# SiLU split between ScalarE and VectorE, row scatter, patch embeddings and TensorE's loop boundary moved in a fused transformer kernel

### Which function is being tuned?

```python
h = concatenate([cls_tok, tok_embed(x)])              # patches @ W.T + b + pos_emb
h = h + ttt_attention(layernorm(h))                   # 8 heads, one inner gradient step
h = h + silu(cos_sum @ proj_cos_w.T + sin_sum @ proj_sin_w.T)   # 64 sines and cosines of h / wavelength
h = h + causal_attention(layernorm(h))                # one head of 64, then layernorm * gamma + beta
t = layernorm(h4 + softmax_attention(h4)) * g + b     # 8 heads of 16, where h4 = layernorm(h)
h = h + gate(t) * expert[argmax(gate(t))](t)          # 8 experts, 128 -> 512 -> 128, gelu
```

### What does the change do?

ScalarE evaluates Tanh in place of Silu, on a projection whose weights are halved, and VectorE forms (tanh + 1) times the projection. The last block's residual gets a tile of its own, which GpSimd copies into `rows` at tick 20, and the scatter of `rows` moves from tick 9 to tick 15. The embedding that stood between the first two score groups moves behind the scores, each embedding goes one place later in `fill`, and the fourth, which stood in tick 1 of the next body, is now issued at the end of this one; GpSimd's fourth packing moves with it, ahead of layer norm 5. Four VectorE steps of the sines move from ticks 21, 23, 25, 27 to 19, 20, 22, 24. TensorE's loop body now begins at tick 14. A bias row shares a buffer to make room.

```diff
+SCATTER_TICK = 15
+TURN_TICK = 14
-STEP_TICKS = (1, 4, 8, 9, 12, 13, 17, 18, 21, 23, 25, 27)
+STEP_TICKS = (1, 4, 8, 9, 12, 13, 17, 18, 19, 20, 22, 24)
...
-        h3_tok = rows[:, :, D:2 * D]
+        h3_tok = sb("h3_tok", [TT, NT, D])
...
             def trig_end(c):
-                need(pool, t_act, TRIG_ACT, "silu", c)
+                need(pool, n_dve, NORM_DVE, "silu", c)
...
-                if tick == 14:
+                if tick == 15:
                     need(pool, b_pe, BACK_PE, "x4T", c)
...
+                if tick == 20:
+                    need_routed(pool, c)
+                    take_waits(pool, pool_waited)
+                    nc.gpsimd.tensor_copy(rows[:, :, D:2 * D], h3_tok[:, :, :]).then_inc(b_pool, 1)
-            def route(tick, c):
-                if tick == 9:
+            def route(tick, c, at):
+                if tick == at:
                     need(pool, r_dve, ROUTE_DVE, "run", c)
+                    take_waits(pool, pool_waited)
+                    need(pool, b_pool, BACK_POOL, "h3copy", c)
...
-                    if tick == 0 and fronts:
-                        pack(3, i + 1)
...
                 if embeds:
                     pack(2, i + 2)
+                    pack(3, i + 2)
+                if backs:
+                    ln(r_dve, ROUTE_DVE, "5", EPS, i - 1, r_pool, ROUTE_POOL)
                 for k in end_steps.values():
                     step(k)
-                if backs:
-                    ln(r_dve, ROUTE_DVE, "5", EPS, i - 1, r_pool, ROUTE_POOL)
...
-            v.tensor_copy(proj_w[:, :], bk[:, 0, 256:384]).then_inc(su_dve, 1)
+            v.tensor_scalar(proj_w[:, :], bk[:, 0, 256:384], 0.5, None, ALU.mult).then_inc(su_dve, 1)
...
-                    need_routed(dve, c)
+                    need(dve, b_pool, BACK_POOL, "h3copy", c - 1)
                     for t in range(NT):
                         i = v.scalar_tensor_tensor(out=h3_tok[:, t], in0=z_tok[:, t], scalar=rstd["y"][:, t:t + 1],
                                                    in1=hb3_tok[:, t], op0=ALU.mult, op1=ALU.add)
...
+            def silu(c):
+                need(dve, t_act, TRIG_ACT, "tanh", c)
+                flat = silu_tok[:, :, :].rearrange("p t d -> p (t d)")
+                v.scalar_tensor_tensor(out=flat, in0=flat, scalar=1.0, in1=acc_flat[0:TT, 0:NT * D], op0=ALU.add,
+                                       op1=ALU.mult).then_inc(n_dve, 1)
...
                     if trigs and g == 0:
+                        silu(i)
+                    if trigs and g == 1:
                         norm_stats(i)
...
                 a.activation(silu_tok[:, :, :].rearrange("p t d -> p (t d)"), acc_flat[0:TT, 0:NT * D],
-                             ACT.Silu).then_inc(t_act, 1)
+                             ACT.Tanh).then_inc(t_act, 1)
...
                     scores(1, i, c)
-                    if i == 0:
-                        fill(1)
...
-                fill(2)
+                fill(1)
...
                 transposed(on_tok, bk_flat).then_inc(b_pe, 1)
-                fill(3)
+                fill(2)
...
                 i.then_inc(b_pe, 1)
+                fill(3)
+                fill(4)
...
-                for tick in range(TICKS):
-                    if fronts and tick == 1:
-                        embed(IMGS - 1, i + 1)
...
-            with pe.Fori(3, CHUNKS - 2) as i:
-                body(i)
+            ticks(0, TURN_TICK, 3)
+            with pe.Fori(3, CHUNKS - 3) as i:
+                ticks(TURN_TICK, TICKS, i)
+                closing(i)
+                ticks(0, TURN_TICK, i + 1)
+            ticks(TURN_TICK, TICKS, CHUNKS - 3)
+            closing(CHUNKS - 3)
             body(CHUNKS - 2, embeds=False)
```

More of the change, by code:

```diff
@@ L93 @@
 TRIG_DVE = tuple(f"{s}{g}" for g in range(NI) for s in ("k", "add", "and"))
-TRIG_ACT = (*(f"{s}{g}" for g in range(NI) for s in ("cos", "sin")), "csT", "silu")
+TRIG_ACT = (*(f"{s}{g}" for g in range(NI) for s in ("cos", "sin")), "csT", "tanh")
 TRIG_PE = (*(f"{s}{g}" for g in range(NI) for s in ("mmcos", "mmsin")), "proj")
 TRIG_POOL = ("h2",)
-NORM_DVE = ("bn3", "ln3", "x3")
+NORM_DVE = ("silu", "bn3", "ln3", "x3")
 NORM_POOL = ("eps3", "rstd3", "hb3")
@@ L115 @@
             *(f"s4_{r}" for r in range(2 * IMGS)), "qm0", "qm1", "rsum", "on")
-BACK_POOL = ("epsy", "rstdy", "eps4", "rstd4", "x4b")
+BACK_POOL = ("epsy", "rstdy", "eps4", "rstd4", "x4b", "h3copy")
 ROUTE_PE = ("tT", "gate", "rank")
@@ L277, in vit_tower @@
         we_col = sb("we_col", [128, HD])
-        bq_row = sb("bq_row", [1, 2, NJ, 32])
-        bk_row = sb("bk_row", [1, 2, NJ, 32])
+        bq_row, bk_row = (wnew[0:1, 2 * k:2 * k + 2].rearrange("p g (j i) -> p g j i", j=NJ) for k in range(2))
         odd_w = attn_flat[0:C * PS, 1024:1024 + PS // 2 * D]
@@ L405, in vit_tower, with need_routed @@
         dve_waited, pool_waited, sp_waited, act_waited = (sem(f"{n}_waited") for n in ("dve", "pool", "sync", "act"))
+        def need_routed(eng, c):
+            if not isinstance(c, int) or c > 0:
+                eng.wait_ge(routed, 80 * c)
         def take_waits(engine, waited):
@@ L642, in step @@
                     store_tile(k - 2)
-            for m in range(3):
+            for m in range(IMGS):
                 pack(m, 0)
@@ L655, in body @@
                             pack(m, i + 2)
-                    if routes:
-                        route(tick, i - 2)
                     if backs:
                         back(tick, i - 1)
+                    if routes:
+                        route(tick, i - 2, SCATTER_TICK if backs else RUN_TICK)
                     if fronts:
@@ L1007, in route @@
                         v.tensor_copy(pad_start[:, :], run[0:1]).then_inc(padded_at, 1)
-            def need_routed(eng, c):
-                if not isinstance(c, int) or c > 0:
-                    eng.wait_ge(routed, 80 * c)
             dve.wait_ge(su_dve, SU_DVE)
@@ L1473, in trig_step @@
                 if tick == 0:
-                    need(pe, t_act, TRIG_ACT, "silu", c - 1)
+                    need(pe, n_dve, NORM_DVE, "silu", c - 1)
                     need(pe, b_act, BACK_ACT, f"pv_{IMGS - 1}", c - 2)
@@ L1600, in weighted @@
                 else:
-                    need(pe, t_act, TRIG_ACT, "silu", trig_c)
+                    need(pe, n_dve, NORM_DVE, "silu", trig_c)
                 for g in range(2):
@@ L1708, in back_end @@
                 i.then_inc(b_pe, 1)
+                fill(3)
+                fill(4)
             pe.wait_ge(copied_w, 16)
-            for m in range(IMGS - 1):
+            for m in range(IMGS):
                 embed(m, 0)
@@ L1714, in _, with ticks @@
             pe.wait_ge(su_dve, SU_DVE)
-            def body(i, embeds=True, fronts=True, trigs=True, backs=True, routes=True, steps={}, end_steps={}):
-                for tick in range(TICKS):
-                    if fronts and tick == 1:
-                        embed(IMGS - 1, i + 1)
+            def ticks(first, end, i, fronts=True, trigs=True, backs=True, routes=True, steps={}):
+                for tick in range(first, end):
                     if backs:
@@ L1729, in body, with closing @@
                         step(k)
+            def closing(i, embeds=True, trigs=True, backs=True, end_steps={}):
                 def fill(k):
@@ L1738, in body @@
                 else:
-                    for k in range(IMGS):
+                    for k in range(IMGS + 1):
                         fill(k)
+            def body(i, embeds=True, fronts=True, trigs=True, backs=True, routes=True, steps={}, end_steps={}):
+                ticks(0, TICKS, i, fronts, trigs, backs, routes, steps)
+                closing(i, embeds, trigs, backs, end_steps)
             body(-1, trigs=False, backs=False, routes=False)
```

### Where does the old version spend its time?

The page is one execution under the profiler, slowest core; times in us unless marked ns, Lnnn a source line. Parts: engine busy times, 40 slices in busy tenths (PEclk is TensorE's granted clock), DMA queues, the critical chain, the costliest instruction groups (busy, mean ns, idle before and its releaser), DMA issues.

```text
span 2932.0 us, 55603 instructions
## 1 busy us (share of the span) xinstructions
PE 2150.3 (73%) x20869; PEld 1417.9 (48%) x20869; DVE 2097.7 (72%) x4261; ACT 1680.4 (57%) x1526; POOL 703.2 (24%) x547
## 2 busy tenths in 40 slices
PE   3577776777777776777677777767777868677678
PEld 2434453545454454545354545444454535256467
DVE  2588878786878687886878787878788686733233
ACT  0275767565747566666656575756566666633233
POOL 1113221222313041313122221313041211113044
PEclk6687879796878788887879787888788785868589
DMA  7613030302122130303030212112030000047455
GB/s 93 71 13 49 7 46 7 49 10 38 21 30 30 13 46 13 46 13 45 3 50 10 38 21 37 22 21 38 13 46 1 9 1 5 6 126 170 112 144 150
DMA packets 166505, 121.86 MB, mean 42 GB/s; under 512 B 40343, under 2 KB 157015, under 8 KB 166224
## 3 DMA queue, kind: packets, MB, share of 16 engines
q1 hardware_dynamic: 127632, 91.57, 20.4%
q0 software_dynamic: 14336, 14.46, 1.9%
q10 hardware_dynamic: 24256, 12.00, 1.6%
HBM read 95.64 MB, written 23.02 MB: 40 GB/s over the span
## 4 chain that ended last, share of the span: by engine, by line
PE 38%; DVE 24%; issue 13%; ACT 12%; POOL 7%; DMA 2%; SPq 1%; ACTq 1%; DVEq 0%; POOLq 0%
DVE kbuf L846 6%; PE psum L1415 6%; ACT trig_buf L1208 6%; PE psum L1480 6%; PE psum L1589 5%; PE psum L1605 4%; POOL rstd L559 3%; DVE m L913 3%; ACT trig_buf L1275 3%; DVE bn L774 2%; DVE kbuf L854 2%; PE psum L1400 2%; DVE x_room L787 2%; PE psum L1435 1%; PE psum L1653 1%
## 5 line engine op out<-in xcount | busy, mean ns | idle before, releaser
L1208 ACT ACTIVATE trig_buf<-kbuf 128x2320 f32<-128x2320 int16 x512 | 1067.7, 2134 | 124.6 <-PE psum L1480 91.9
L1480 PE MATMUL psum<-trig_buf,trig_w 128*32 128x290 f32 x8192 | 693.4, 466 | 133.2 <-ACT trig_buf L1208 127.3
L846 DVE TENSOR_SCALAR kbuf<-x2T,lut_s,lut_b 128x580 int16<-128x580 f32 x1024 | 620.6, 667 | 6.9 <-ACT x2T L1171 6.9
L1480 PEld LDWEIGHTS psum<-trig_buf,trig_w 128*32 128x32 f32 x8192 | 238.2, 120 | 447.0 <-ACT trig_buf L1208 230.7
L856 DVE TENSOR_SCALAR kbuf<-kbuf 128x4640 int16<-128x4640 int16 x256 | 354.5, 1385 | 8.8
L1415 PE MATMUL psum<-packed_room,patch_w_room 96*128 96x143 f32 x1024 | 211.6, 384 | 89.3 <-POOL packed_room L583 81.8
L1415 PEld LDWEIGHTS psum<-packed_room,patch_w_room 96*128 96x128 f32 x1024 | 199.2, 276 | 103.8 <-POOL packed_room L583 83.3
L1275 ACT ACTIVATE trig_buf<-psum 73x1160 f32<-73x1160 f32 (+1 forms) x128 | 145.0, 1133 | 182.0 <-PE psum L1589 181.8
L556 POOL TENSOR_SCALAR ve<-mv 116x5 f32<-116x5 f32 x80 | 29.6, 370 | 857.6 <-DVE mv L779 857.4
L1589 PE MATMUL psum<-qk_room 32*73 32x145 f32 (+1 forms) x2048 | 146.9, 426 | 113.2 <-ACT trig_buf L1275 110.0
L913 DVE TENSOR_REDUCE m<-psum 73x8 f32<-73x1160 f32 (+1 forms) x128 | 173.7, 1357 | 71.1 <-PE psum L1571 71.1
(11 more groups left out here) (337 smaller groups left out, 3464.9 us busy)
## 6 DMA issues: line engine op xcount, KB each, us to landing
patch_room<-in_x_dram SPq DMA_DIRECT2D x192, 143.0 KB, 4.3
patch_room<-in_x_dram SPq DMA_DIRECT2D x192, 142.3 KB, 6.0
expert_rows<-pad_rows SPq DMA_DIRECT2D x58, 129.0 KB, 7.4
patch_room<-in_L_ffn_W_dram SPq DMA_DIRECT2D x14, 256.0 KB, 3.5
trig_w<-in_L_ffn_W_dram SPq DMA_DIRECT2D x13, 256.0 KB, 3.3
patch_room<-expert_rows SPq DMA_DIRECT2D x12, 258.0 KB, 4.6
trig_w<-expert_rows SPq DMA_DIRECT2D x11, 258.0 KB, 4.3
patch_room<-in_L_ffn_W_dram ACTq DMA_DIRECT2D x10, 256.0 KB
```

Source lines behind the costliest of these rows:

```text
L846: i = v.tensor_scalar(kbuf[:, b, 1, j], x2T[:, :], lut_s[:, n:n + 1], lut_b[:, n:n + 1], ALU.mult, ALU.add)
L1208: a.activation(trig_buf[:, g % 2, cs], kbuf[:, g % KB, cs], ACT.Sin, bias=MINUS_PI, scale=FROM_LUT).then_inc(t_act, 1)
L1480: i = mm(acc_ps[32 * j:32 * j + 32, half, 0:HALF], trig_w[:, at:at + 32], trig_buf[:, g % 2, cs, j, HALF * half:HALF * half + HALF], start ...
```

### What were the times without the change?

| | |
|---|---|
| median time | 2935.71 us (3 runs, 2932.0 to 2938.29) |
| profiled execution, its own time | 2933.7 us |
| its span in the trace | 2932.0 us |
| TensorE (PE) busy | 2150.3 us (73%) |
| VectorE (DVE) busy | 2097.7 us (72%) |
| ScalarE (ACT) busy | 1680.4 us (57%) |
| GpSimd (POOL) busy | 703.2 us (24%) |
| granted TensorE clock, mean | 0.807 of full speed |
| chain that ended last | PE 38%; DVE 24%; issue 13%; ACT 12%; POOL 7%; DMA 2% |

### Did it help?

The edit saved 1.1% of the run time.

The changed kernel took 2906.95 us (median of 4 runs, 2901.11 to 2909.45) where the kernel before took 2937.0 us beside it. The ratio is 0.989, with a 95% interval of 0.987 to 0.992: about 32 us faster, a third of the 91 us forecast, and above the top of the range (2900). The profiled execution has a span of 2907.7 us and a mean granted TensorE clock of 0.806, against 2932.0 us and 0.807.

A forecast was written before the change was run, and what follows sets the result against it. Around the change the chain passes between engines with none full, so each wait removed should shorten the body. The terms sum as 2936 - 20 - 36 - 40 - 20 + 25, about 2845 us, range 2790 to 2900.

The forecast's parts named there:

- The table load between SiLU and exponentials: ScalarE's table load between projection and first exponential, 1.28 us in each of 16 chunks, would go: 20 us.
- The embedding amid the scores: It holds TensorE 4.11 us while ScalarE waits for scores; moving it saves 2.8 us a chunk, in 13 chunks 36 us.
- The fourth embedding behind the output projection: Issued there, it should be done when VectorE's normalized tokens are ready for TensorE's transposes: 3 us, 13 times, some 40 us.
- The loop's turn: The loop's turn at tick 14 was said to fall into idle time and was given nothing.
- VectorE's product and GpSimd's copy: Work the change adds on these two engines, said to fall into idle time and given nothing.
- The scatter's wait and the earlier steps together: Scatter wait (2.23 us where it shows) goes, steps fill VectorE's 2.55 us before the first maximum: 1.5 us a chunk, 20 us.
- 25 us given back to TensorE's clock: TensorE, at 0.807 of its clock, may be granted less, and VectorE takes over part of the chain: 25 us back.
- third term: The fourth embedding issued straight behind the output projection, ahead of TensorE's transposes: 3 us, 13 times, some 40 us.
- The way to the slower side: Low-clock embeddings delay transposes 4 us, GpSimd's scatter and wait cost another 4, table load stays: near 2950 us; slower, chance 0.05.

### Why was the prediction too fast?

The main cause of the outcome: the change moves GpSimd's fourth packing of patches ahead of VectorE's loop turn, and this releases image loads that fill the DMA queues for 20 us, from 7 us ahead of the turn. VectorE then stands idle for 7 to 9 us at ten turns, until an 8 KB instruction packet that had two loads ahead of it has come. With the second image load (and the one behind it) held until VectorE had turned, and nothing else changed, the kernel took 2844.5 us instead of 2907; with the loads left and VectorE's loop written out, 2853.0 us. Both undo the same loss, by about 55 and 48 us as ratios to the kernel before. These two runs show that the turn and the loads are both needed. That the packets are VectorE's own is not named by the profile, but 33 packets of 8 KB, three for each turn, are gone when its loop is written out, and at all ten turns it resumes 1.9 to 2.0 us after the first of them ends.

The forecast went by terms, and here is each of them:

- The table load between SiLU and exponentials goes, 20 us. Right: of the 16 loads ahead of the exponentials one is left, and the first exponential starts 0.61 us after the tanh's start, where it was 2.01 us after that of the SiLU. With the tanh alone in the old kernel, the stretch from the score maxima to the end of the weighted sums took 34.6 us where it had taken 36.0 at the same granted clock of 0.58: 1.4 us, close to the load's 1.28. That kernel as a whole gained 31 us (19 to 43), more than the load; two bodies ahead of the loop gained most, with a higher granted clock in that stretch (0.95 and 0.71 for 0.62 and 0.58), and the cause of this is open. The Trainium skill, ScalarE: Activation LUTs, on table sets, puts tanh in the exponential's set; the trace agrees.
- The embedding amid the scores, 2.8 us a chunk. Right: from the maxima to the end of the weighted sums a body went from 34.7 us to 34.0 with the tanh alone, and to 31.2 with the whole change.
- The fourth embedding behind the output projection, 3 us a body, with no cost set against it. This is the step that failed. The gain is there: a body took 157.0 us with the fourth packing and embedding put back at the head of the next body, 152.9 with them moved and the loads held. About 2.5 us of this lie between the class-token copy and the write of the residual, which in the kernel before follow the embedding and TensorE's transposes on the chain. Part of it I had not seen: GpSimd's packing no longer runs beside VectorE's norm, which took 3.30 us beside it and 1.37 us without. The Trainium skill, SBUF — State Buffer, on the two separate sides, says that VectorE and GpSimd share a pair of ports as an exclusive lock; that fits these numbers. But the packing also frees the buffer into which the next images are loaded, and I gave this nothing. It cost 5 us at ten turns of VectorE, with the knock-on about 55 us, as much as the gain: with the fourth packing and embedding put back alone the kernel took 2900.4 us, as fast as the whole change.
- The loop's turn "falls into idle time", nothing. I looked at TensorE's turn, which the diff names, and that one shows no cost. VectorE's turn, which the diff doesn't touch, I did not look at: the diff moves transfers in front of it. VectorE's product and GpSimd's copy, which I also put at nothing, weren't measured by themselves.
- The scatter's wait and the earlier steps together, 1.5 us. Half wrong. The wait for the scatter (14.7 us in all) went. But "earlier steps fill VectorE's 2.55 us idle" looked only at the first maximum. Moving two steps out of the maxima left four of them bare, 1.06 us each, where one had been. With the steps put back alone the kernel took 2865.8 us, and a body took 58.0 us from the residual to the end of the maxima in place of 60.4: the moved steps cost 2.4 us a body where I had counted a gain.
- 25 us given back to TensorE's clock. Wrong: it stayed (0.807 before, 0.806 after) and rose when the losses went, to 0.817 with the loads held, 0.826 with the steps back, and 0.832 with both, at 2807.7 us. In the changed kernel TensorE runs out of work at the end of VectorE's stall and then its clock falls from its upper level (2.4 GHz) to its lower (1.2 GHz), as two stretches show (us, PE busy, ..., granted clock, DMA share, GB/s):

```profile
1021.00:1024.00 3.00, 2.74 (x30) 1.64 (x28) 0.00 (x0) 2.48 (x3) 0.00 (x0) 1.00 1.15 134
1024.00:1029.00 5.00, 0.00 (x0) 0.00 (x0) 4.46 (x9) 0.73 (x2) 0.00 (x0) 0.68 0.99 115
```

The 2844.5 us measured with the loads held lie on the 2845 forecast by luck, by errors that cancel: about 34 us lost in the maxima (2.4 us in 14 bodies) against the clock's 25 us that were never lost and a larger third term. Without either loss the kernel takes 2807.7 us. The way to the slower side was looked for in GpSimd's waits and in embeddings that delay TensorE's transposes at the low clock. It didn't come true: the part of a body from the class-token copy to the residual, in which both would show, went from 46.0 us to 43.5, and the table load went.

### What carries over to other kernels?

When a change makes a buffer free earlier, follow the transfers that this releases to what else is on the queues at that time. Here this was the fetch of an engine's instructions at its loop turn, and the wait for it showed as "issue" or under the name of an engine that had long been done. Both remedies tried here worked: to hold such loads until the turn is past, and to write that engine's loop out. To count the instruction packets of two kernels that differ in one engine's loop tells which packets are that engine's. And in a ping-pong between two engines, count the rounds that have filler work in them before moving filler elsewhere.

### What did the runs show of the hardware?

- What a loop turn of VectorE costs hangs on the loads that are queued ahead of an 8 KB instruction packet. In ten turns each, VectorE stood idle for no time with none ahead of it (the kernel before, packet 3 us ahead of the turn), for up to 2.4 us with one load of six transfers ahead, and for 6.6 to 8.9 us with two, at about 130 GB/s; the same code written out had no idle time. Wherever VectorE waited, it went on 1.7 to 2.1 us after the end of that packet.
- The Trainium skill, Runtime: NRT & Kernel Launch, on instruction fetch mechanics, says that a taken branch out of the window forces a DMA fetch before execution goes on. The trace agrees in that 33 packets, three for each turn, go with VectorE's loop; but in the kernel before, the packets were there and the turn showed no wait.
- A full queue alone doesn't make the stall. With the fourth packing put back, the loads ran from 9 us ahead of the turn to 14 us behind it, and VectorE stood for 0 to 0.8 us. In the kernel before, the loads' packets began 1 us ahead of the turn, behind the instruction packet, and there was no gap.
